# FFN output product: one fp32 product per group of experts against three fp32r products of rounded halves, issued by pairs of groups

## The diff under test

The outputs become three fp32r products per group: `prod` and `uo` are each held as a rounded high half and a rest. ScalarE rounds the weighed product (`split_hi`), GpSimd subtracts for groups 0 to 5 and VectorE for groups 6 and 7 (`split_product`). The outputs are issued by pairs of groups for all four token tiles: the first pair after the weights of group 5, which is before v and w of group 7, the other three after the last group. The halves stand in rings of four, `prod` in a ring of six. The rows after the first norm are kept in the room of `u` and no longer copied by a DMA; for that `x` is loaded twice in each chunk and GpSimd adds one bias to each copy. The folded `uo` is split in the prologue, whose norm and rounding move between other jobs. In a chunk VectorE now does its running sum and the second rest before `correction`, and `softplus` of the chunk before comes ahead of the groups. All of the last chunk's second norm and its step sizes' last steps move into the scan, at later units. Some buffers of the scan are padded to 128 bytes.

```diff
...
+        stats = sp.sb("stats", [P, TPC, 6])
+        uo_hi, uo_lo = sp.sb("uo_hi", [P, NG, D], F32R), sp.sb("uo_lo", [P, NG, D], F32R)
+        x_hi, x_lo = sp.sb("x_hi", [P, KT, CH], F32R), sp.sb("x_lo", [P, KT, CH], F32R)
...
-        prod = place(NG, CH)
+        ky = place(2, CH)
+        prod = place(SLOTS_F, CH)
...
-        x_hi, x_lo = (room[:].rearrange("p a k c -> p a (k c)") for room in t.block)
+
+        prod_hi, prod_lo = ([room[:, a] for room in (first, x_part) for a in range(2)] for first, x_part in
+                            ((t.block[0][:].rearrange("p a k c -> p a (k c)"), x_hi[:]), (t.block[1][:].rearrange("p a k c -> p a (k c)"), x_lo[:])))
+        in_uo = Region(t.uo)
+        x, wp, oT = in_uo(TPC, D), in_uo(KT, D), in_uo(2, KT, P)
...
-            def load_x(p):
-                after(eng, xl_used, p)
+            def load_x(p, again):
+                if again:
+                    emptied(eng, p - 1, ("proj", 1))
+                else:
+                    after(eng, xl_used, p)
                 eng.dma_start(x[:], t.x.rearrange("(n p) d -> p n d", p=P)[:, ds(p * TPC, TPC), :]).then_inc(x_loaded, 16)
 
-            def load_res(c):
-                eng.wait_ge(x1_ready, c + 1)
-                if c == 0:
-                    eng.wait_ge(folded_ready, 1)
-                elif c < LAST:
-                    filled(eng, c, ("x2T", KT - 1))
-                eng.dma_start(t.last_rows if c == LAST else res[:], x1[:]).then_inc(res_loaded, 16)
-
...
-            load_x(1)
-            load_res(0)
-            for c in range(1, NCH):
-                if c < LAST:
-                    load_x(c + 1)
-                load_res(c)
+            load_x(0, True)
+            load_x(1, False)
+            eng.wait_ge(split, len(splits))
+            eng.dma_start(sel, t.sel).then_inc(sel_loaded, 16)
+            load_x(1, True)
+            for p in range(2, NCH):
+                load_x(p, False)
+                load_x(p, True)
...
-            def add_biases(p):
-                eng.wait_ge(x_loaded, 16 * p + 16)
-                after(eng, x1_ready, p)
-                nc.gpsimd.tensor_tensor(y[:], x[:], pb[:].unsqueeze(1).to_broadcast([P, TPC, D]), ALU.add).then_inc(biased, 1)
-                eng.wait_ge(biased, 2 * p + 1)
-                nc.gpsimd.tensor_tensor(x[:], x[:], bump[:].unsqueeze(1).to_broadcast([P, TPC, D]), ALU.add).then_inc(biased, 1)
-
-            for p in range(NCH):
-                add_biases(p)
+            eng.wait_ge(const_loaded, 16 * 4)
+
+            def add_bias(p, vector, again):
+
+                eng.wait_ge(x_loaded, 16 * (2 * p + again + 1))
+                nc.gpsimd.tensor_tensor(x[:], x[:], vector[:].unsqueeze(1).to_broadcast([P, TPC, D]), ALU.add).then_inc(biased, 1)
+
+            def split_product(c, g):
+
+                eng.wait_ge(prod_hi_ready, NG * c + g + 1)
+                nc.gpsimd.tensor_tensor(prod_lo[g % RING4], prod[:, g % SLOTS_F], prod_hi[g % RING4].bitcast(F32),
+                                        ALU.subtract).then_inc(lo_by_pool, 1)
+
+            add_bias(0, pb, 0)
+            add_bias(0, bump, 1)
+            add_bias(1, pb, 0)
+            for c in range(NCH):
+                if c + 1 < NCH:
+                    add_bias(c + 1, bump, 1)
+                if c + 2 < NCH:
+                    add_bias(c + 2, pb, 0)
+                for g in range(LO_BY_POOL):
+                    split_product(c, g)
 
         @block.tensor
...
-            def outputs(c):
+            def biases(c):
+
+                eng.wait_ge(wT_ready, c + 1)
+                after(eng, o_read, 2 * c)
+                for n in range(2):
+                    nc.tensor.matmul(o_ps[:, n], wT[:, 2 * n * P:(2 * n + 1) * P], bo_wide[:], start=True, stop=False)
+                    nc.tensor.matmul(out_half(2 * n + 1), wT[:, (2 * n + 1) * P:(2 * n + 2) * P], bo_wide[:, 0:D], start=False, stop=False)
+
+            def outputs(c, pair):
+
+                if pair == 0:
+                    biases(c)
+                if 2 * pair + 1 < LO_BY_POOL:
+                    eng.wait_ge(lo_by_pool, LO_BY_POOL * c + 2 * pair + 2)
+                else:
+                    eng.wait_ge(lo_by_vector, (NG - LO_BY_POOL) * (c + 1))
                 for j in range(TPC):
-                    if j % 2 == 0:
-                        after(eng, o_read, 2 * (c - 1) + j // 2 + 1)
                     tok = slice(j * P, (j + 1) * P)
-                    nc.tensor.matmul(out_half(j), wT[:, tok], t.bo_stack[:], start=True, stop=False)
-                    for g in range(NG):
-                        if j == 0:
-                            emptied(eng, c, ("weight", g))
-                        mm = nc.tensor.matmul(out_half(j), prod[:, g, tok], t.uo[:, g], start=False, stop=g == NG - 1)
-                    mm.then_inc(o_ready, 1)
+                    for g in (2 * pair, 2 * pair + 1):
+                        mm = exact(out_half(j), prod_hi[g % RING4][:, tok], prod_lo[g % RING4][:, tok], uo_hi[:, g], uo_lo[:, g],
+                                   False, g == NG - 1 and j % 2 == 1)
+                    if pair == NG // 2 - 1:
+                        mm.then_inc(o_ready, 1)
+                if pair < NG // 2 - 1:
+                    mm.then_inc(pair_used, 1)
 
...
-                outputs(c)
+                    if use == ("weight", 5):
+                        outputs(c, 0)
+                for pair in range(1, NG // 2):
...
             def log_of(c):
                 eng.wait_ge(corr_ready, c)
                 nc.scalar.activation(expn_at(c), expn_at(c), ACT.Ln, bias=one[:]).then_inc(log_ready, 1)
+
+            def split_hi(c, g):
+                emptied(eng, c, ("weight", g))
+                if g >= RING4:
+                    eng.wait_ge(pair_used, 3 * c + (g - RING4) // 2 + 1)
+                else:
+                    after(eng, o_ready, TPC * c)
+                nc.scalar.copy(prod_hi[g % RING4], prod[:, g % SLOTS_F]).then_inc(prod_hi_ready, 1)
...
                         read_x1(c, raw)
+                    if g in (4, 6, 7):
+                        split_hi(c, (0, None, 2, 4)[g - 4])
+                        split_hi(c, (1, None, 3, 5)[g - 4])
                     if g == 6 and not first:
                         expn_of(c)
                 if not last:
-                    for a in range(2):
-                        round_hi(c, raw, a)
-                if not first:
+                    round_hi(c, raw, 0)
+                split_hi(c, 6)
+                split_hi(c, 7)
+                if not last:
+                    round_hi(c, raw, 1)
+                if not first and not last:
                     log_of(c)
 
...
+                        eng.wait_ge(small_loaded, 16 * 11)
+                    if n == INNER + 8:
                         deviation1(BEFORE, 1)
-                        write_x1(BEFORE)
+                        eng.wait_ge(less_ready, 1)
+                    if INNER + 8 <= n < INNER + 8 + TPC:
+                        row = write_row(BEFORE, n - INNER - 8)
+                        if n == INNER + 8 + TPC - 1:
+                            row.then_inc(x1_ready, 1)
+                    if n == FIRST_ROUNDED + 3:
+                        round_hi(BEFORE, raw0, 1)
...
-            nc.scalar.copy(t.block[0][:, 0], t.first_w[:, 0]).then_inc(next_hi_ready, 1)
             nc.scalar.copy(hi[0][:], first_rows[:, 0]).then_inc(next_hi_ready, 1)
             nc.scalar.copy(hi[1][:], first_rows[:, 1]).then_inc(next_hi_ready, 1)
-            nc.scalar.copy(t.block[1][:, 0], t.first_w[:, 1]).then_inc(next_hi_ready, 1)
             nc.scalar.activation(t.par[:, 1], t.first_par[:, 0], ACT.Exp).then_inc(par_ready, 1)
-            eng.wait_ge(var_ready, BEYOND)
-            nc.scalar.activation(std[:, 0:2], mv[:, 0:2, 1], ACT.Sqrt, bias=eps[:]).then_inc(std_ready, 1)
+            log_of(LAST)
+            eng.wait_ge(pair_used, 3 * NCH)
+            for m in range(KT):
+                nc.scalar.copy(t.block[m][:, 0], t.first_w[:, m]).then_inc(next_hi_ready, 1)
 
         @block.vector
...
-                    after(eng, o_ready, TPC * c)
-                nc.vector.tensor_tensor(prod[:, g], ps(c, ("v", g)), ky[:, g % 2], ALU.mult).then_inc(dve_read, 1)
+                    after(eng, lo_by_pool, LO_BY_POOL * c)
+                if g >= SLOTS_F:
+                    eng.wait_ge(lo_by_pool, LO_BY_POOL * c + g - SLOTS_F + 1)
+                nc.vector.tensor_tensor(prod[:, g % SLOTS_F], ps(c, ("v", g)), ky[:, g % 2], ALU.mult).then_inc(dve_read, 1)
                 emptied(eng, c, ("v", g))
                 eng.sem_inc(ky_used, 1)
 
...
                 filled(eng, c, ("weight", g))
-                nc.vector.tensor_tensor(prod[:, g], ps(c, ("weight", g)), prod[:, g], ALU.mult).then_inc(dve_read, 1)
+                nc.vector.tensor_tensor(prod[:, g % SLOTS_F], ps(c, ("weight", g)), prod[:, g % SLOTS_F], ALU.mult).then_inc(dve_read, 1)
+
+            def split_product(c, g):
```

(133 more changed lines are left out.)

85 lines of the change are left out of this document (39 added, 46 removed).

## The computation

```python
def _fused_branch(Q_side, K_side, V, W, U, b, ...):
    xV = jnp.einsum('btd,kdr->btkr', Q_side, V)
    yW = jnp.einsum('btd,kdr->btkr', K_side, W)
    cum_yW = jnp.cumsum(yW, axis=1)
    prod = xV * cum_yW
    h = jax.nn.gelu(Q_side @ router_w1.T + router_b1, approximate=False)
    weights = jax.nn.softmax(h @ router_w2.T + router_b2 + expert_bias, axis=-1)
    out = jnp.einsum('btkr,kdr->btd', prod * weights[..., None], U)
    out = out + weights @ b
    n_valid = jnp.arange(1, Q_side.shape[1] + 1, dtype=Q_side.dtype)
    return out / n_valid[None, :, None]
...
out = fwd + alpha_bi * inv
return out @ W_O.T
...
x = _layernorm(x + attention(x))     # layer 0
x = _layernorm(x + ffn(x))           # layer 0: the stage of the change
x = _layernorm(x + scan(x))          # layer 1: dt = softplus(x @ W_dt.T + b_dt + dt_bias)
x = _layernorm(x + mixture(x))
```

## Baseline

| | before |
|---|---|
| median of 3 runs | 2428.38 us |
| lowest and highest | 2426.06 and 2429.75 us |
| profiled execution, its own time | 2427.1 us |
| its span | 2425.4 us |
| granted clock, mean | 0.987 |
| busy: PE / DVE / ACT / POOL | 95% / 79% / 59% / 43% |
| window 1065 to 1125 us (60 us of the FFN): PE / DVE / ACT / POOL busy | 59.69 / 37.94 / 27.48 / 4.76 us |

### Profiler output for the unedited kernel

One profiled execution on the slowest core, in us unless ns is written; L12 is line 12 of the kernel. 1 busy time (PEld: TensorE's weight loads), 2 busy tenths in 40 slices (PEclk: granted clock), 3 DMA queues, 4 the chain that ended last, 5 costly groups with the idle time before them and its releaser, 6 DMA issues. The chain is left out here.

```text
span 2425.4 us, 40617 instructions
## 1 busy us (share of the span) xinstructions
PE 2300.6 (95%) x13519; PEld 1485.9 (61%) x13519; DVE 1913.3 (79%) x4360; ACT 1423.1 (59%) x2606; POOL 1040.9 (43%) x1031
## 2 busy tenths in 40 slices
PE   8999999999999999899999999999999999999992
PEld 5433333333333333578777777788888777887781
DVE  3888888888888882556666668999999989898366
ACT  3476776777667667435555546656565676654420
POOL 3512212111122211100001005999999887898464
PEclk9999999999999999999999999999999999999996
DMA  8543322222333202200000001111111231124794
GB/s 260 173 72 71 66 53 53 53 53 53 70 65 75 53 23 72 67 9 23 22 27 18 18 10 62 53 66 53 66 53 61 71 115 63 66 74 163 231 330 151
DMA packets 111910, 190.30 MB, mean 78 GB/s; under 512 B 15972, under 2 KB 74136, under 8 KB 108504
## 3 DMA queue, kind: packets, MB, share of 16 engines
q1 hardware_dynamic: 84472, 150.49, 23.2%
q10 hardware_dynamic: 21088, 20.45, 2.5%
q0 software_dynamic: 6144, 16.79, 2.1%
HBM read 104.39 MB, written 78.79 MB: 76 GB/s over the span
## 5 line engine op out<-in xcount | busy, mean ns | idle before, releaser
L664 ACT ACTIVATE ssm_in_dt<-att_s 128x512 f32<-128x512 f32 (+3 forms) x1280 | 598.9, 536 | 248.7 <-PE att_s L567 174.3
L567 PE MATMUL att_s<-att_qs,att_ks 64*128 64x512 f32 (+3 forms) x1280 | 439.0, 421 | 25.2 <-ACT ssm_in_dt L664 23.3
L552 PE MATMUL att_s<-att_ks,att_qs 64*128 64x512 f32 (+3 forms) x1280 | 439.9, 424 | 6.7 <-DVE ssm_in_u L798 4.0
L567 PEld LDWEIGHTS att_s<-att_qs,att_ks 64*128 64x128 f32 x1280 | 205.5, 184 | 366.5 <-ACT ssm_in_dt L664 320.8
L2453 POOL TENSOR_TENSOR ssm_cc<-ssm_cc,ssm_h 128x512 f32<-128x512 f32 x256 | 332.4, 1299 | 78.6 <-DVE ssm_h L2549 69.6
L2462 POOL TENSOR_TENSOR ssm_out_z<-ssm_out_z,ssm_cc 128x512 f32<-128x512 f32 x256 | 338.0, 1320 | 0.1
L476 POOL TENSOR_SCALAR_AFFINE_SELECT ssm_in_dt<-ssm_in_dt 128x256 f32<-128x256 f32 x256 | 104.3, 408 | 533.1 <-ACT ssm_in_dt L664 519.7
L600 PE MATMUL att_o_ps<-ssm_in_dt,att_vst 128*32 128x512 f32 (+3 forms) x2560 | 299.8, 540 | 4.1 <-ACT ssm_in_dt L664 2.5
L2240 ACT ACTIVATE ssm_cc<-seam_banks,seam_par 128x512 f32<-128x512 f32 x256 | 198.5, 775 | 153.1 <-PE seam_banks L2034 153.0
L763 DVE CUSTOM_DVE_ANT_0 att_hid<-att_s,att_hidden 128x512 bf16<-128x512 f32 (+3 forms) x512 | 224.8, 487 | 65.9 <-PE att_s L552 65.5
L757 DVE CUSTOM_DVE_ANT_0 att_hid<-att_s,att_near 128x512 bf16<-128x512 f32 x384 | 246.3, 686 | 31.7 <-PE att_s L552 31.4
(11 more groups left out here) (366 smaller groups left out, 4177.4 us busy)
## 6 DMA issues: line engine op xcount, KB each, us to landing
qk_halves<-ssm_in_dt SPq DMA_DIRECT2D x64, 256.0 KB, 3.0
scan_halves<-seam_block SPq DMA_DIRECT2D x32, 512.0 KB, 2.9
seam_block<-scan_halves SPq DMA_DIRECT2D x32, 512.0 KB, 3.4
moe_sorted<-att_hidden SPq DMA_DIRECT2D x31, 512.0 KB, 9.5
moe_answers<-ssm_cc ACTq DMA_DIRECT2D x62, 256.0 KB, 4.1
att_stage_q<-qk_halves SPq DMA_DIRECT2D x96, 128.0 KB, 4.4
att_stage_k<-qk_halves SPq DMA_DIRECT2D x96, 128.0 KB, 6.1
ssm_raw<-in_w_bc SPq DMA_DIRECT2D x30, 256.0 KB, 3.3
```

What stands on the lines that cost most here:

```text
L552: mm = nc.tensor.matmul(s1[:, S1_BANK[at], 0:hi - lo], qs[p % 3][half(b), I * P:(I + 1) * P], ks[p % 3][half(b), lo:hi], start=True, stop= ...
L567: mm = nc.tensor.matmul(s12[:, S2_BANK[turn], 0:hi - lo], ks[p % 3][half(b), J * P:(J + 1) * P], qs[p % 3][half(b), lo:hi], start=True, st ...
L664: nc.scalar.activation(prob[:, b, step % 2, x * CH + lo:(x + 1) * CH], s12[:, S2_BANK[turn], 0:CH - lo], ACT.Exp, scale=1.0 / HD).then_inc ...
```

## A guess before measuring

TensorE, never idle in the FFN, was taken to set each chunk's cost, with the chain behind the last w withholding most of the gain. Terms +7 (six chunks), -2 (first and last), +1 (prologue), +2 (scan); forecast 2435 us, range 2411 to 2454.

## Measured

New time over old: 1.0157, so slower.

| | before | changed |
|---|---|---|
| median | 2430.33 us (8 runs) | 2467.85 us (8 runs) |
| lowest to highest | 2426.06 to 2431.86 | 2465.93 to 2470.86 |
| span of the profiled execution | 2425.4 us | 2467.1 us |
| granted clock, mean | 0.987 | 0.981 |

The ratio is 1.0157 (95% interval 1.0146 to 1.0168): 37.5 us slower. The prediction, 2435 us with a range up to 2454, had the direction and missed the size.

What follows compares the result with a forecast made beforehand.

Steps and rivals of the forecast that it cites:

- The outputs fall from 14.0 to about 12 us a chunk: FFN outputs on TensorE: 96 half-width products at 0.115 to 0.12 us plus 0.6 us of biases, about 12 us against 14.0.
- The chain behind the last w takes 16.5 to 17.5 us up to proj 0, where the kernel had 19.2, and the first pair laid ahead of w costs 3.4: Chunk's end: ScalarE and VectorE's chain shortens the part behind w by about 2.2 us; the first pair adds 3.4.
- +1.2 us in six chunks, +7: FFN chunks: the first pair's 3.4 us less about 2.2 us saved behind w, +1.2 us in each of six chunks.
- The first and last chunks give back 2 us: First and last FFN chunks: claimed to give back 2 us against the loss in the six others.
- The prologue costs +1: Prologue: eight more splits on VectorE, claimed to cost +1 us.
- A subtraction on VectorE stretches where GpSimd works beside it, and GpSimd's new rests fall just there: Chain behind w: VectorE's subtraction out of SBUF stretches to 2.72 us beside GpSimd, where its new rests fall.
- The scan starts +2 us later: Scan's start: it comes behind a norm of four tiles instead of two, claimed to cost +2 us.
- If the chain stays hidden, 2414 us: Strongest way to the other side: chain hidden behind hidden 1 and 2, the whole 16 us less 2 remain, 2414 us.
- the 16 us that the cheaper products could have given: FFN outputs: about 12 us instead of 14.0 a chunk, 8 x 2 = 16 us, which most chunks were not expected to get.

## Looking back

### Why the prediction missed the size

**The main cause.** The change also moved two small operations of the step sizes on VectorE, and each put a chain of VectorE and ScalarE in front of TensorE in the middle chunks: `correction`, now behind the second rest of the rows, makes ScalarE's logarithm late and with it proj 0, and `softplus`, now ahead of the first multiply, makes the multiplies late. With the product and everything else of the change kept and only these two put back, the kernel took 2434.3 us instead of 2467.9 us, 3.2 us above the kernel before. That is 34.4 of the 37.5 us. `correction` back alone gave 19.0 us, `softplus` back alone 17.3 us; each of these figures is good to about 4 us.

**"The outputs fall from 14.0 to about 12 us a chunk": right, within half a microsecond.** Matmuls of 256 columns in fp32r followed each other at 0.121 us, where 0.115 to 0.12 was estimated. A chunk's outputs took 12.4 us of work and one wait of 0.5 us for GpSimd.

**"The chain behind the last w takes 16.5 to 17.5 us up to proj 0, where the kernel had 19.2, and the first pair laid ahead of w costs 3.4": right.** Proj 0 is TensorE's first matmul that needs ScalarE's copy of the turned rows. The chain took 16.9 us (last w ended at about 1129.1, proj 0 began at 1146.0) and the pair with its biases 3.5 us. TensorE waited 2.4 us there. The +1.2 us a chunk that were summed from it are in the measured time, and `correction` at its later place, 1.9 us, is in this chain.

**"+1.2 us in six chunks, +7": this step failed, because three costs stood in no term.** The five chunks in the middle should have grown by 6 us and grew by 28, 4.6 to 6.5 us each. With `correction` put back alone they took 290.5 us together, and with `softplus` back as well 276.7: the place of `softplus` cost 13.9 us. The clock cost 5.2 us. These two and the 6 us make 25; the rest of 3 us is of the size of the waits for GpSimd's rests.

- The place of `softplus`. Before, its 2.4 us lay between the two residual sums, while VectorE waited for the outputs. Now they come after the norm's second half and directly ahead of the first multiply, whose input had been ready 3.3 us before it began. The ring of five banks hands this to TensorE: it waited 1.4 to 1.7 us for the second multiply and again further on, 9.6 us in all, plus 2.9 us for the weights. The description of the change names this move, and the prediction has no term for it. The 2.4 us also pushed the first norm under GpSimd's add of a bias: its four instructions took 2.91 us instead of 1.67. With `softplus` put back alone they took 1.67 us again and the 9.6 us fell to 0.4. How much of the cost is the 2.4 us and how much this collision stays open.
- The clock. In three of the five chunks the granted clock fell right after the wait for proj 0. The windows of 3 us around proj 0 show two chunks with the same wait, of 2.4 us (columns: us, busy time of PE, PEld, DVE, ACT, POOL with counts, PEclk, DMA share, GB/s):

```profile
1205.00:1208.00 3.00, 2.01 (x5) 1.68 (x6) 0.27 (x4) 2.01 (x4) 0.00 (x0) 0.61 0.03 5
1145.00:1148.00 3.00, 2.00 (x10) 1.77 (x11) 0.29 (x4) 2.02 (x4) 0.00 (x0) 1.00 0.00 0
```

```profile
1205.99 3.49 PE L1153 MATMUL seam_banks<-fus_uo 128*128 128x256 f32 x8 [2.38 <-ACT fus_uo L1310]
```

  At the lower level, 1.2 GHz instead of 2.4, the eight matmuls of proj 0 took 3.49 us against 1.97 us in the other chunk, and the three chunks took 61.6 to 61.9 us where the other two took 60.0. So the price of the wait was 2.4 us in two chunks and 4.1 in three. With `correction` put back alone the wait was 0.45 us and proj 0 took 1.97 us in all five chunks. The Trainium skill, page "TensorE: Matmul & The Clock Gate", section "What's actually happening", has the array's clock throttled by default and released by the engine's activity. This trace shows both levels, but the lower one followed only three of five equal waits.
- The waits for GpSimd's rests. Before the third pair of the outputs TensorE waited 0.5 us in each chunk, 3.6 us in seven. With GpSimd's rests cut to 8 of 512 columns, and both operations back, this wait was gone.

**"The first and last chunks give back 2 us": wrong.** Cut at each chunk's last multiply, the first chunk grew by 3.2 us, as it now holds the first pair's 3.5 us, the second gave 0.9 back, the last grew by 1.0, and the stretch from there to the end, which the last chunk's first pair has left, grew by 0.5. Together this is +3.8 us, where the prediction has 0 with its +2 for the scan. With both operations put back it was +0.1.

**"The prologue costs +1": too small.** It grew by 5.8 us in the profiled execution and by 4.3 us once both operations were back. Without the eight splits it was 2.5 us shorter. The rest is probably the first norm, now behind two splits, for whose rows TensorE waits 3.9 to 4.3 us; no run showed that alone.

**"A subtraction on VectorE stretches where GpSimd works beside it, and GpSimd's new rests fall just there": right.** The first rest took 2.15 us where it had taken 1.22 us. With GpSimd's rests cut to 8 of 512 columns it took 1.22 us again, and the kernel with both operations back took 3.7 us less. The Trainium skill, page "SBUF — State Buffer", section "SBUF: two separate sides", has VectorE and GpSimd take turns at one pair of ports for a whole instruction, where VectorE reads two inputs from SBUF; the runs agree: the weighings, which read one input from PSUM, kept their 0.69 us while GpSimd subtracted beside them.

**"The scan starts +2 us later": right in kind, somewhat small.** TensorE waited 5.4 us ahead of the scan's first matmul, where it had waited 2.5, and 2.9 us instead of 1.0 at the next wait. That the norm of four tiles is the cause was not shown alone.

**"If the chain stays hidden, 2414 us": no kernel here came near.** Even with both operations back there is no gain. TensorE's work in a chunk is shorter by a little over a microsecond (54.0 us busy in a period of 60.0, against 55.1 in 55.4), and TensorE's waits take it back. In the FFN's loop, with both operations back, it waited 5.4 us (before: 3.0) for `multiply` at the matmul that spreads the weights, 4.1 us ahead of the third pair and 2.3 us ahead of proj 0, and the prologue's 4.3 us come on top. With only one of the three products left, 61 us of work less, the changed kernel still took 2447.7 us, only 20.9 us less: most of the bound had moved from TensorE to the chain.

**The sum itself.** The terms make +8 us on 2428.4, 2436 us, where 2435 was written; this changes nothing.

**What stays open.** The attention, which the change doesn't touch, ended 4.1 us later in the profiled execution of the changed kernel than in that of before, and 1.7 to 2.1 us later in the three profiled ones with both operations back. Part of the 41.7 us between the spans is this; its cause was not looked for. So about 2 of the 34.4 us may not belong to the two operations. Open too is what `softplus` costs without the collision with GpSimd's add.

### What to carry to other kernels

When an engine that sets the time is relieved, list every operation that moves on the others, however small, and ask of each which idle stretch it leaves and what it now stands in front of: 2.4 us of softplus and 1.9 us of correction, moved by a few lines, cost 34 us, twice the 16 us that the cheaper products could have given. Slack must be counted at each hand-over, not by busy shares: VectorE and ScalarE were busy for under 70% of the chunk and still bounded it. And price a wait of TensorE with the clock it may lose, here 1.7 us on top of 2.4 us.

### What the runs showed of the hardware that I had not expected

The same wait of 2.4 us in front of the same instruction cost the clock in three chunks and not in two: the granted clock was 0.61 in the 3 us around proj 0 at 1205.99 and 1.00 at 1146.00. With `softplus` put back it happened in two chunks of five, behind waits of 2.7 and 2.4 us. In the kernel with one product, whose longest such wait was 4.3 us, the mean granted clock fell to 0.973. ScalarE loaded the logarithm's table while it still waited for the data, at 1139.02 for an activation at 1142.23, so here only the activation itself, 1.15 us, came on top of the late input.
